# Mamba recurrence on one Trainium2 core: two decay products as one VectorE instruction over two PSUM banks

**Profiler page.** The page is one execution under the profiler, slowest core; times in us unless marked ns, Lnnn a source line. Parts: engine busy times, 40 slices in busy tenths (PEclk is TensorE's granted clock), DMA queues, the critical chain, the costliest instruction groups (busy, mean ns, idle before and its releaser), DMA issues. The chain is left out here.

```text
span 2439.6 us, 44789 instructions
## 1 busy us (share of the span) xinstructions
PE 2183.3 (89%) x13753; PEld 1618.7 (66%) x13753; DVE 2016.6 (83%) x3782; ACT 1685.6 (69%) x3652; POOL 1368.4 (56%) x1724
## 2 busy tenths in 40 slices
PE   5999999999579999999999999999999999999880
PEld 3556665556356776777777677776777777677870
DVE  2666666666449999999999999999999999999993
ACT  0444444444278887988888798887978889798850
POOL 2688888888345555645556454555645545463630
PEclk8999999999679999999999999999999999999995
DMA  4111111111100000000000000000000000000128
GB/s 127 33 54 54 53 53 50 51 54 41 41 9 1 18 6 14 14 6 14 10 14 6 14 14 5 19 6 14 13 7 14 6 18 6 14 6 5 53 101 280
DMA packets 71044, 80.37 MB, mean 33 GB/s; under 512 B 12182, under 2 KB 63193, under 8 KB 68762
## 3 DMA queue, kind: packets, MB, share of 16 engines
q1 hardware_dynamic: 65626, 69.13, 8.7%
q10 hardware_dynamic: 5184, 8.39, 1.0%
HBM read 43.94 MB, written 33.55 MB: 32 GB/s over the span
## 5 line engine op out<-in xcount | busy, mean ns | idle before, releaser
L598 ACT ACTIVATE decay<-dtT,decay_rate 128x256 f32<-128x256 f32 x2048 | 869.4, 495 | 0.2
L494 PE MATMUL bank<-ident,decay 128*128 128x128 f32 x4096 | 622.7, 275 | 114.4 <-DVE fresh L714 39.5
L504 PEld LDWEIGHTS bank<-ident,scaled 128*128 128x128 f32 x4096 | 485.5, 142 | 233.2 <-issue 202.0
L504 PE MATMUL bank<-ident,scaled 128*128 128x128 f32 x4096 | 623.5, 275 | 2.1 <-POOL scaled L445 2.0
L494 PEld LDWEIGHTS bank<-ident,decay 128*128 128x128 f32 x4096 | 471.0, 141 | 159.5 <-ACT decay L598 127.2
L445 POOL TENSOR_SCALAR scaled<-state,bc 128x512 f32<-128x512 f32 x384 | 276.4, 727 | 432.7 <-DVE state L714 403.6
L445 POOL TENSOR_SCALAR scaled<-fresh,bc 128x512 f32<-128x512 f32 x384 | 284.0, 748 | 317.5 <-DVE fresh L714 260.7
L704 DVE TENSOR_TENSOR bank<-bank,fresh 128x512 f32<-128x512 f32 x512 | 341.3, 698 | 58.1 <-PE bank L494 55.1
L704 DVE TENSOR_TENSOR bank<-bank,state 128x512 f32<-128x512 f32 x512 | 336.5, 696 | 28.6 <-PE bank L494 22.9
L714 DVE SCALAR_TENSOR_TENSOR state<-dtx,bc,bank 128x512 f32<-128x512 f32 x512 | 358.6, 744 | 0.0
L714 DVE SCALAR_TENSOR_TENSOR fresh<-dtx,bc,bank 128x512 f32<-128x512 f32 x512 | 358.5, 744 | 0.0
(11 more groups left out here) (139 smaller groups left out, 3587.6 us busy)
## 6 DMA issues: line engine op xcount, KB each, us to landing
xt<-in_x_dram SPq DMA_DIRECT2D x64, 128.0 KB, 2.2
resid<-x SPq DMA_DIRECT2D x64, 128.0 KB, 1.7
normed<-xh SPq DMA_DIRECT2D x64, 128.0 KB, 1.7
xg<-normed SPq DMA_DIRECT2D x64, 128.0 KB, 2.1
ssm_out<-yo SPq DMA_DIRECT2D x32, 256.0 KB, 2.0
fin_r<-resid SPq DMA_DIRECT2D x8, 1024.0 KB, 13.2
mask_bc<-in_mask_BxS_ik_dram SPq DMA_DIRECT2D x64, 64.0 KB, 2.9
fin_y<-ssm_out SPq DMA_DIRECT2D x32, 128.0 KB, 3.0
```

The costliest lines, as they stand in the source:

```text
L494: mm = pe.transpose(dec_bank[i % DECAY_BANKS][:, m * P:(m + 1) * P], decay[:, i // BLOCK % 2, n % GROUP, m, t % HALF * P:(t % HALF + 1) * ...
L504: mm = pe.matmul(y_bank[t % HALF][:, m * P:(m + 1) * P], scaled[:, i % RING, m * P:(m + 1) * P], ident[:, :], is_transpose=True, start=Fal ...
L598: act.activation(decay[:, block % 2, e // CB, m, :], dtT[par][:, m, half * HTOK:(half + 1) * HTOK], ACT.Exp, scale=decay_rate[:, m, n:n + ...
```

**Starting point.**

| | before |
|---|---|
| measured time, median of 3 | 2447.25 us (2446.96 to 2453.5) |
| profiled execution: time / span | 2441.37 us / 2439.6 us |
| PE (TensorE matmul) busy | 2183.3 us, 89% |
| DVE (VectorE) busy | 2016.6 us, 83% |
| ACT (ScalarE) busy | 1685.6 us, 69% |
| POOL (GpSimd) busy | 1368.4 us, 56% |
| mean granted TensorE clock | 0.965 |

**Reference program.**

```python
A = -jnp.exp(A_log)                                  # (512, 16)
def step(hst, inp):                                  # hst: (128, 512, 16)
    dt_t, B_t, C_t, x_t = inp
    dA = jnp.exp(dt_t[:, :, None] * A)
    hst = hst * dA + (dt_t * x_t)[:, :, None] * B_t[:, None, :]
    y = jnp.einsum('bds,bs->bd', hst, C_t)
    return (hst, y)
_, ys = jax.lax.scan(step, h0, inputs)
```

**Patch.** The eight PSUM banks become one tensor of 8 x 512 columns, so that two neighbouring banks can be addressed at once. The two products of a pair become one instruction of 1024 columns, over two banks and two neighbouring states; it waits until both items are turned, and both updates wait for it, as it raises the count of products (`s_kept`) by two when it is done.

```diff
-        bank = [ctx.enter_context(nc.psum_tensor(f"bank{i}", [P, 512], F32)) for i in range(8)]
+        banks = ctx.enter_context(nc.psum_tensor("banks", [P, 8, 512], F32))
+        bank = [banks[:, i, :] for i in range(8)]
...
         dec_bank = bank[2:2 + DECAY_BANKS]
+        dec_pair = [banks[:, 2 + i:4 + i, :] for i in range(0, DECAY_BANKS, 2)]
...
-            def keep_state(c, i):
+            def keep_pair(c, i):
 
                 n, t = item_of(i)
-                h = state[:, n, :] if t % HALF == 0 else fresh[:, n % GROUP, :]
-                ve.wait_ge(s_turned, c * ITEMS + i + 1)
-                reached(ve, s_state, c * ITEMS + i + 1 - GROUP)
-                ve.tensor_tensor(dec_bank[i % DECAY_BANKS][:, :], dec_bank[i % DECAY_BANKS][:, :], h, ALU.mult)\
-                    .then_inc(s_kept, 1)
+                h = state[:, n:n + 2, :] if t % HALF == 0 else fresh[:, n % GROUP:n % GROUP + 2, :]
+                pair = dec_pair[i % DECAY_BANKS // 2]
+                ve.wait_ge(s_turned, c * ITEMS + i + 2)
+                reached(ve, s_state, c * ITEMS + i + 2 - GROUP)
+                ve.tensor_tensor(pair, pair, h, ALU.mult).then_inc(s_kept, 2)
...
                     if scan:
-                        keep_state(c, i)
-                        keep_state(c, i + 1)
+                        keep_pair(c, i)
```

**Effect.** New time over old: 1.0156, so slower.

| | before | after |
|---|---|---|
| measured time, median | 2452.94 us (2446.96 to 2453.5, and one of 8066.56; 5 runs) | 2487.41 us (2484.34 to 2487.84, 5 runs) |
| ratio to before | | 1.0156, 95% interval 1.0139 to 1.0173 |
| profiled execution: time / span | 2441.37 / 2439.6 us | 2487.84 / 2486.1 us |
| recurrence, first product to last update | 1664.0 us | 1700.0 us |

The change makes the kernel 1.6% slower. The two spans differ by 46.5 us, but 10.4 of these lie ahead of the first product, at 708.7 us before and at 719.1 us after, in instructions that the change does not touch. What lies behind the last update took 66.9 and 67.0 us. The change is in the recurrence: +36.0 us, and the medians differ by 34.5 us.

The account below looks back on a forecast made before the run. The prediction took VectorE to bound the recurrence. About 65 us for the longer pairs and some 10 us of waits for TensorE, added to the time before, gave a forecast of 2520 us, range 2462 to 2570 us.

Parts of the forecast that it names:

- VectorE sets the pace: Recurrence: VectorE works 479 of 500 us, TensorE keeps it waiting 37.1 us in 1000; a pair's VectorE cost reaches the end.
- The wide instruction lasts 1.24 us: Product of a pair on VectorE: one instruction of 1024 columns, estimated at 1.06 ns a column, takes 1.24 us.
- The first update must wait for its end: Updates after the wide product: the first waits until that ended and its count is seen; 1.34 us replace 1.19 us.
- the size of that wait: Between wide product and first update on VectorE: about 0.10 us for one wait, from 0.21 us seen over two.
- this term of the sum: Products of a pair on VectorE: 0.15 us more on 512 pairs, less one in eight with the gating product, about 65 us.
- A late TensorE can no longer hide behind the first product: Start of the wide product: it needs both turned items; 77 such waits in 1000 us add some 10 us.
- The strongest way to the other side: First update starts as the wide product's last columns leave: 1.14 us a pair, 0.05 us times 512 saved, 2421 us; faster 0.10.

Follow-up runs that it names:

- both joins: Kernel before, still two products; first product waits for both turned items, both updates wait for both products: 2504.1 us, ratio 1.0216.

**Why the prediction was right in direction and range, and too high in size.**

The main cause of the measured outcome: with one instruction for both products, its updates can't start before its end is counted, while before, the first update overlapped the second product. With only this wait put into the kernel before, which kept its two products, the recurrence grew by 36.2 us (2486.65 us, ratio 1.0145), as much as by the whole change (36.0 us; 2487.41 us, ratio 1.0156). The change does two more things, which cancel: the later start, as the product waits for both turned items, cost 17.7 us alone and 15.1 us on top of the updates' wait, and merging the two instructions gave 15.3 us back.

Point by point:

- VectorE sets the pace, so what a pair costs there goes straight into the end. True in direction only. TensorE, busy for 467.7 of the same 500 us, was a close second, and VectorE's waits for it were longer than the 37.1 us in 1000 us that I went by: 51.8 us, counted from the slots (a slot is the time from the start of an instruction to the start of the next). The wait of the updates for both products, put into the kernel before without the rest of the change, made the slots of VectorE's products and updates 64.0 us longer, but its waits for TensorE fell from 87.1 to 58.9 us, so only 36 us were left at the end. In the other direction, merging two products that had both joins took 33.2 us off these slots, and the waits for TensorE rose by 17.7 us. About 8 of these, an estimate, are no lateness of TensorE: a wide product that waits for it starts 0.094 us behind the end of the turning, where one of 512 columns starts 0.037 us behind (140 x 0.057 us). So of a loss on VectorE 28.2 of 64.0 us were taken back, and of a gain some 10 of 33.2 us, beside the late start.
- The wide instruction lasts 1.24 us, an estimate from a 256-column and a 512-column instruction. It lasted 1.226 us. The Trainium skill, in "VectorE: DVE Perf Modes", section on the TRN2 errata, states (N + 151) / 0.96 ns for an fp32 tensor_tensor add of N columns; the estimate from it is 691 ns for 512 and 1224 ns for 1024, and the records of the products, 690 to 698 and 1226 to 1228 ns in the means, agree.
- The first update must wait for its end. It did: it started 0.036 us behind the recorded end (median; 0.043 in the mean), where the gating product, which is independent of it, started 0.091 us ahead of that end. The Trainium skill, in "Perfetto Trace Analysis", section on the DVE / Act engine instruction, puts an instruction's recorded end, and its semaphore update, at the acknowledgement of its last write, and lets the next instruction begin reading earlier, when the execution is over; these two numbers agree with that.
- **The step that failed is the size of that wait.** I took 0.10 us behind the end, half of the 0.21 us that a VectorE instruction waited behind the scaling of the output rows. That wait has another form and is not two waits: VectorE first waits for its own count, in an instruction of its own, and only then raises a second one. In the change the update itself carries the wait in 386 of the 450 pairs whose updates come next, and starts 0.035 us behind the end; in the other 64 a separate wait instruction stands between, and it starts 0.091 us behind, near what I took for all. So a pair of products went from 1.201 to 1.269 us (1.226 + 0.043), 0.07 us more and not 0.15, and this term of the sum was 30.6 us, less 4.2 us for the 62 pairs with the gating product between, and not 65 us. The updates add 4 us that the sum did not have: the second started 0.663 us behind the first instead of 0.655.
- A late TensorE can no longer hide behind the first product: 10 us. In the change, VectorE's waits for it are 4.6 us longer (87.1 to 91.7 us). That the size is near is luck, as this is what is left over of larger things: the later start alone cost 17.7 us, and a VectorE that needs longer for a pair is held less.
- The strongest way to the other side was an update that starts as the last columns leave, with 1.14 us a pair. That is the slot of the wide product in the 62 pairs where the gating product follows it, 1.14 us, and it was not that of the 450 others, where its own update follows. With a convolution tap or the product with the tanh put between in 106 of these, their slot fell to 1.14 us too, and the changed kernel took 2479.2 us.
- The chances were 0.85 for slower and 0.05 for the same. The direction is clear, as the interval of the ratio begins at 1.0139. But if a difference of less than 2% counts as the same, 1.0156 is the outcome that I gave 0.05.

The Trainium skill, in "VectorE: DVE Perf Modes", section on rules for kernel authors, advises for chained VectorE instructions not to fuse for speed, and to make their number small rather than that of the semaphores. Read for this change, which has 512 instructions fewer, the second half would let it gain; the measurement decides otherwise, ratio 1.0156. Two products with both waits in place took 2504.1 us, and there the merging did gain 15.3 us in the recurrence: that half held once the updates waited for both products anyway.

**What to carry to other kernels.**

In this kernel two products of independent items hid each other's end. Merging them saved one start-up (0.07 us) and exposed one end to what needed the result next (0.13 us: 1.269 instead of 1.139 us). So before merging, look at what follows: with an independent instruction behind it the merged product took 0.07 us less than the two, with its consumer behind it 0.07 us more. A merged instruction also starts only when the last of its inputs is there, which alone cost 17.7 us here. And where a second engine is nearly as busy, expect only a part of a gain or loss of the first at the end: here 36 of 64.0 us.

**What the runs showed that was not expected.**

- An update that waits for the product just before it starts 0.036 us behind the recorded end (median), after the wide product as after one of 512 columns (0.035 us), so 0.13 us later than an independent successor, which starts 0.09 us ahead of that end. Where the wait stands in a separate wait instruction, as in 64 of the 450 pairs of the change whose updates come next, the update starts 0.09 us behind the end.
- Behind an update that had such a wait, the next update starts a little later: 0.664 to 0.665 us in the median after the first one's start, against 0.655 us without the wait, in all four kernels whose updates wait for both products. No run shows why.
- The part ahead of the recurrence, whose instructions are the same in all six kernels, ended between 708.7 and 722.1 us in the six profiled executions. TensorE, with the same instructions there, was busy 634.1 us at a mean granted clock of 0.92 in the shortest of them, and 646.4 us at 0.91 in the longest, while VectorE's busy time stayed at 406.8 to 407.1 us. A difference of ten microseconds between two spans has to be located before it is put down to a change.
